# A four-layer graph network on one core: layer norms by bn_stats, resident buffers cleared by GpSimd

## The diff under test

In the setup GpSimd, and no longer VectorE, clears `sums` and `aux` and writes -1e9 into four rows of `aux`. Every layer norm of the first-table and node phases takes mean and variance by `bn_stats` and `bn_aggr`, one block of 128 features at a time, instead of two reductions, a subtraction and ScalarE's squares. In the first-table phase and the first node phase ScalarE applies the norm and the clipping in one activation for each block (`norm_relu`); in the second and third node phase VectorE applies it by seven `tensor_scalar` operations. In the first node phase GpSimd adds the bias of the inner layer norm to the loaded x, and VectorE centres, scales and adds in seven `scalar_tensor_tensor` operations each. The tile `new` gets a second buffer.

```diff
@@ -278,19 +278,24 @@
                             ins = pe.matmul(ptile[:, c], vb[:, 2 + j, :], ind[:, j, c], start=(j == 0), stop=(j == 1))
                     ins.then_inc(mmd, 1)
+            @block.gpsimd
+            def _(pool):
+                g = nc.gpsimd
+                g.memset(aux[:], 0.0).then_inc(cleared, 1)
+                pool.wait_ge(cleared, 1)
+                g.memset(aux[0:H, :], -1e9)
+                g.memset(sums[:], 0.0).then_inc(cleared, 1)
+
             @block.vector
             def _(dve):
                 v = nc.vector
                 c = Chain(dve, chain)
-                v.memset(sums[:], 0.0)
-                v.memset(aux[:], 0.0)
                 v.memset(ones[:], 1.0)
                 v.memset(epsc[:], EPS)
                 v.memset(st[:], 0.0)
                 v.memset(hi[:], 0.0)
                 c(v.memset(lo[:], 0.0))
-                c(v.memset(aux[0:H, :], -1e9))
                 dve.wait_ge(loaded, 64)
                 c(v.tensor_copy(dstf[:], dsti[:]))
...
@@ -491,32 +496,40 @@
     turn(None, (STEPS - 1, 1))
-def norm_vector(nc, dve, c, ev, it, k, xin, xc, sq, s, squaring=None, rooting=None):
+def norm_vector(nc, dve, c, ev, it, k, x, stats, mv, s, meanwhile=None, centre=None):
     v = nc.vector
-    c(v.tensor_reduce(s[:, 0:BATCH], xin, AX, ALU.add))
-    c(v.tensor_scalar(s[:, 8:8 + BATCH], s[:, 0:BATCH], -1.0 / D, None, ALU.mult))
-    v.tensor_tensor(xc, xin, s[:, 8:8 + BATCH].unsqueeze(2).to_broadcast([P, BATCH, D]), ALU.add).then_inc(ev["centred"].sem, 1)
-    if squaring:
-        squaring()
-
-    ev["squared"].wait(dve, it, k)
-    v.tensor_reduce(s[:, 16:16 + BATCH], sq, AX, ALU.add).then_inc(ev["varied"].sem, 1)
-    if rooting:
-        rooting()
-
+    dve.nop(nofuse=True)
+    for b in range(BATCH):
+        ins = v.bn_stats(stats[:, b, :], x[:, b, :])
+    c(ins)
+    dve.nop(nofuse=True)
+    for b in range(BATCH):
+        ins = v.bn_aggr(mv[:, b, :], stats[:, b, :])
+    ins.then_inc(ev["varied"].sem, 1)
+    if centre:
+        ev["varied"].wait(dve, it, k)
+        centre()
+    if meanwhile:
+        meanwhile()
     ev["rooted"].wait(dve, it, k)
-    c(v.reciprocal(s[:, 32:32 + BATCH], s[:, 24:24 + BATCH]))
-    c(v.tensor_tensor(xc, xc, s[:, 32:32 + BATCH].unsqueeze(2).to_broadcast([P, BATCH, D]), ALU.mult))
-
-
-def norm_scalar(nc, act, ev, it, k, xc, sq, s, epsc):
-
-    ev["centred"].wait(act, it, k)
-    nc.scalar.activation(sq, xc, ACT.Square).then_inc(ev["squared"].sem, 1)
+    c(v.reciprocal(s[:, 8:8 + BATCH], s[:, 0:BATCH]))
+    return v.scalar_tensor_tensor(out=s[:, 16:16 + BATCH], in0=mv[:, :, 0], scalar=-1.0, in1=s[:, 8:8 + BATCH],
+                                  op0=ALU.mult, op1=ALU.mult)
+
+
+def root_scalar(nc, act, ev, it, k, mv, s, epsc):
+
     ev["varied"].wait(act, it, k)
-    nc.scalar.activation(s[:, 24:24 + BATCH], s[:, 16:16 + BATCH], ACT.Sqrt, bias=epsc[:], scale=1.0 / D).then_inc(ev["rooted"].sem, 1)
+    nc.scalar.activation(s[:, 0:BATCH], mv[:, :, 1], ACT.Sqrt, bias=epsc[:]).then_inc(ev["rooted"].sem, 1)
+
+
+def norm_relu(nc, out, x, s):
+
+    for b in range(BATCH):
+        ins = nc.scalar.activation(out[:, b, :], x[:, b, :], ACT.Relu, scale=s[:, 8 + b:9 + b], bias=s[:, 16 + b:17 + b])
+    return ins
 def blocks_of(table, it):
...
@@ -629,7 +643,7 @@
                 with pool.Fori(0, STEPS // 2) as half:
                     i = half * 2
                     for r in range(2):
-                        ev["centred"].wait(pool, i + r - 2)
+                        ev["normed"].wait(pool, i + r - 2)
                         ev["ef_mm"].wait(pool, i + r - 2)
                         pool.nop(nofuse=True)
...
@@ -688,10 +702,13 @@
             @block.scalar
             def _(act):
-                for n in ("squared", "rooted", "copied", "ef_out"):
+                for n in ("rooted", "normed", "copied", "ef_out"):
                     ev[n].start(act)
-                with in_one_block(nc, act, STEPS) as it:
-                    norm_scalar(nc, act, ev, it, 1, xc[:], sq[:], s, epsc)
+                def each(it, r):
+                    root_scalar(nc, act, ev, it, 1, mv, s, epsc)
+                    ev["ready"].wait(act, it)
+                    ev["turned"].wait(act, it - 1)
+                    norm_relu(nc, xc, xin[:, r], s).then_inc(ev["normed"].sem, 1)
                     ev["ef_mm"].wait(act, it)
                     act.nop(nofuse=True)
                     nc.scalar.activation(efw[:, ds(it * (EC * G * H), EC * G * H)], pe_[:, 0:EC * G * H], ACT.Copy)\
...
@@ -744,13 +765,13 @@
                     if now:
                         it, r = now
-                        n = Chain(dve, nchain, it * 4)
+                        n = Chain(dve, nchain, it * 2)
                         dve.wait_ge(xl[r], (it - r) * 8 + 16)
-                        ev["turned"].wait(dve, it - 1)
-                        norm_vector(nc, dve, n, ev, it, 1, xin[:, r], xc[:], sq[:], s, rows, parts)
-                        assert n.n == 4
-                        v.tensor_single_scalar(xc[:], xc[:], 0.0, ALU.max).then_inc(ev["normed"].sem, 1)
+                        ev["normed"].wait(dve, it - 1)
+                        norm_vector(nc, dve, n, ev, it, 1, xin[:, r], stats, mv, s, rows).then_inc(ev["ready"].sem, 1)
+                        parts()
+                        assert n.n == 2
                         f = Chain(dve, fchain, it * TERMS)
                         dve.wait_ge(rawl[r], (it - r) * 8 + 16)
...
@@ -1509,10 +1530,12 @@
+        stats = sb("stats", [P, BATCH, 6])
+        mv = sb("mv", [P, 2, BATCH, 2])
         nrm = sb("nrm", [P, BATCH, D])
-        sq = sb("sq", [P, BATCH, D])
-        s = sb("s", [P, 40])
-        new = sb("new", [P, BATCH, D])
+        s = sb("s", [P, 48])
+        s1 = sb("s1", [P, 48])
+        new = sb("new", [P, 2, BATCH, D])
         gm = sb("gm", [P, BC])
         dens = sb("dens", [68, BC])
         rden = sb("rden", [P, BATCH, H])
...
@@ -1558,7 +1581,20 @@
             @block.gpsimd
             def _(pool):
-                load_blocks(nc, pool, ((xold, xin, xl),), ev["xnew_"])
+                if layer == 0:
+                    with pool.Fori(0, STEPS // 2) as half:
+                        i = half * 2
+                        for r in range(2):
+                            ev["xnew_"].wait(pool, i + r - 2)
+                            pool.nop(nofuse=True)
+                            pool.dma_start(xin[:, r], blocks_of(xold, i + r)).then_inc(xl[r], 16)
+                            pool.wait_ge(xl[r], i * 8 + 16)
+                            pool.wait_ge(loaded, 32)
+                            pool.nop(nofuse=True)
+                            nc.gpsimd.tensor_tensor(xin[:, r], xin[:, r], row[:, 1, :].unsqueeze(1).to_broadcast([P, BATCH, D]), ALU.add)\
+                                .then_inc(biased, 1)
+                else:
+                    load_blocks(nc, pool, ((xold, xin, xl),), ev["xnew_"])
             @block.tensor
             def _(pe):
...
@@ -1623,35 +1659,29 @@
                         keep_turned(STEPS - 2)
                     if last:
                         lt, lr = last
+                        root_scalar(nc, act, ev, lt, 1, mv[:, 0], s1 if layer == 0 else s, epsc)
                         if layer == 0:
-                            norm_scalar(nc, act, ev, lt, 1, xc[:], sq[:], s, epsc)
-                            norm_scalar(nc, act, ev, lt, 2, nrm[:], sq[:], s, epsc)
+                            root_scalar(nc, act, ev, lt, 2, mv[:, 1], s, epsc)
+                    if now and layer < 2:
+
+                        ev["pre"].wait(act, it)
+                        ev["xnew_"].wait(act, it - 2)
+                        if layer == 0:
+                            a.activation(new[:, r], new[:, r], ACT.Gelu).then_inc(ev["act_"].sem, 1)
                         else:
-                            ev["centred"].wait(act, lt)
-                            a.activation(sq[:], nrm[:], ACT.Square).then_inc(ev["squared"].sem, 1)
-                    if now and layer < 2:
-
-                        ev["pre"].wait(act, it)
-                        ev["xnew_"].wait(act, it - 1)
-                        if layer == 0:
-                            a.activation(new[:], new[:], ACT.Gelu).then_inc(ev["act_"].sem, 1)
-                        else:
-                            a.activation(new[:], xc[:], ACT.Gelu_apprx_tanh).then_inc(ev["act_"].sem, 1)
+                            a.activation(new[:, r], xc[:], ACT.Gelu_apprx_tanh).then_inc(ev["act_"].sem, 1)
                     if last:
-                        if layer > 0:
-                            ev["varied"].wait(act, lt)
-                            a.activation(s[:, 24:24 + BATCH], s[:, 16:16 + BATCH], ACT.Sqrt, bias=epsc[:], scale=1.0 / D)\
-                                .then_inc(ev["rooted"].sem, 1)
-
-                        ev["normed"].wait(act, lt)
+                        ev["ready"].wait(act, lt)
```

(75 more changed lines are left out.)

## The program it belongs to

```python
def _layernorm(x):                      # over the 128 features of a node, eps 1e-5
    mu = jnp.mean(x, axis=-1, keepdims=True)
    var = jnp.mean(jnp.square(x - mu), axis=-1, keepdims=True)
    return (x - mu) * rsqrt(var + 1e-5)
h = relu(_layernorm(x));  x = x + L0(h)   # attention; ends with layernorm(gelu(out)) * scale + bias
h = relu(_layernorm(x));  x = x + L1(h)   # weighted sum of neighbours, gelu, @ W.T + b, gelu
h = relu(_layernorm(x));  x = x + L2(h)   # tensor product of neighbours with edge harmonics
h = relu(_layernorm(x));  x = x + L3(h)   # mean of neighbours, two products, batch norm
return x
```

## The kernel as it stood

| what | value |
| --- | --- |
| time, median of 3 (lowest to highest) | 9728.78 us (9722.61 to 9732.77) |
| the profiled execution's own time | 9719.44 us |
| its span in the profile | 9717.8 us |
| busy share of PE, DVE, ACT, POOL | 54%, 59%, 25%, 66% |
| last operation of setup on VectorE | 74.33 us, first operation of the next phase on VectorE 78.32 us |
| first-table phase, first to last copy into `t_row` | 108.6 to 289.8 us |
| first node phase, first to last write of `n_new` by VectorE | 2656.0 to 2900.6 us |
| second node phase, first to last Gelu into `n_new` | 5052.9 to 5210.0 us |
| DVE reciprocal of 128x7 in the node phases, mean of 56 | 199 ns |
| PE matmul of the first-table phase for the edge features, 30 in a step | 4.0 or 6.5 us |

### Profiler output for the unedited kernel

One profiled execution on the slowest core, in us unless ns is written; L12 is line 12 of the kernel. 1 busy time (PEld: TensorE's weight loads), 2 busy tenths in 40 slices (PEclk: granted clock), 3 DMA queues, 4 the chain that ended last, 5 costly groups with the idle time before them and its releaser, 6 DMA issues. The chain is left out here.

```text
span 9717.8 us, 147376 instructions
## 1 busy us (share of the span) xinstructions
PE 5268.0 (54%) x37721; PEld 4671.2 (48%) x38033; DVE 5689.1 (59%) x17391; ACT 2464.3 (25%) x7923; POOL 6412.7 (66%) x6773
## 2 busy tenths in 40 slices
PE   5677777777613333333333777777774333333334
PEld 4555555555512333333333777777773333333333
DVE  7899999999873222222236888888885222222223
ACT  2466666666540000000013333333332000000001
POOL 1566666666506777777753777777772777777774
PEclk7899999999955555555656888888886555555556
DMA  5222222222222222222223222222223222222223
GB/s 166 78 48 49 49 49 49 49 49 49 43 68 58 53 53 53 53 53 53 53 62 85 59 60 59 59 59 60 59 59 97 53 53 53 53 53 53 53 53 104
DMA packets 485150, 587.44 MB, mean 60 GB/s; under 512 B 234979, under 2 KB 363559, under 8 KB 485069
## 3 DMA queue, kind: packets, MB, share of 16 engines
q0 software_dynamic: 227104, 500.09, 20.2%
q1 hardware_dynamic: 257742, 86.41, 3.5%
q10 hardware_dynamic: 224, 0.10, 0.0%
HBM read 520.64 MB, written 65.45 MB: 60 GB/s over the span
## 5 line engine op out<-in xcount | busy, mean ns | idle before, releaser
L466 POOL DMA_INDIRECT s_rows<-table,s_slots x3328 | 3159.5, 949 | 1112.1 <-issue 1005.1
L1308 PE MATMUL s_pagg<-s_hot,s_rows 128*128 128x128 f32 x6656 | 1545.7, 426 | 2703.7 <-DMA s_rows<-table,s_slots 2703.7
L1308 PEld LDWEIGHTS s_pagg<-s_hot,s_rows 128*128 128x128 f32 x6656 | 1439.5, 328 | 2809.9 <-issue 2809.9
L466 POOL DMA_INDIRECT a_rows<-table,a_slots x1664 | 1580.1, 950 | 775.6 <-issue 475.8
L466 POOL DMA_INDIRECT p_rows<-table,p_slots x1664 | 1580.5, 950 | 556.3 <-issue 506.5
L1292 DVE TENSOR_TENSOR sums<-sums,s_pagg 128x128 f32 x416 | 120.2, 289 | 2804.1 <-PE s_pagg L1308 2804.1
L1477 PE MATMUL p_pagg<-p_hot,p_prod 128*128 128x128 f32 (+1 forms) x9984 | 1452.9, 318 | 546.7 <-issue 488.2
L1477 PEld LDWEIGHTS p_pagg<-p_hot,p_prod 128*128 128x128 f32 (+1 forms) x9984 | 1418.1, 221 | 581.7 <-issue 581.7
L1077 DVE TENSOR_REDUCE a_tmax<-a_pz 128x4 f32<-128x512 f32 x1664 | 1138.7, 689 | 14.6 <-PE a_pz L887 5.6
L887 PE MATMUL a_pz<-a_partsT,a_pick 96*128 96x128 bf16 x6656 | 690.7, 229 | 160.2 <-DVE a_tmax L1077 108.5
L884 PE MATMUL a_pz<-a_ident,a_far 128*128 128x512 bf16 x1353 | 549.7, 406 | 221.5 <-DVE a_tmax L1077 128.5
(11 more groups left out here) (270 smaller groups left out, 7684.4 us busy)
## 6 DMA issues: line engine op xcount, KB each, us to landing
s_rows<-table,s_slots POOLq DMA_INDIRECT x3328
a_rows<-table,a_slots POOLq DMA_INDIRECT x1664
p_rows<-table,p_slots POOLq DMA_INDIRECT x1664
x<-n_xout SPq DMA_DIRECT2D x42, 448.0 KB
table<-n_hout SPq DMA_DIRECT2D x42, 448.0 KB
t_eft<-in_ef POOLq DMA_DIRECT2D x14, 960.0 KB
shx<-t_fac SPq DMA_DIRECT2D x14, 960.0 KB, 3.9
p_fac<-shx SPq DMA_DIRECT2D x208, 64.0 KB
```

Of the source, the lines that this page charges most:

```text
L466: g.indirect_dma_start(rows[:, r, t, 0:width], None, table, bass.IndirectOffsetOnAxis(slots[:, r * G + t:r * G + t + 1], 0)).then_inc(land ...
L1308: ins = pe.matmul(pagg[:, q, 0:P], rows[:, r, t, :], hot[:, q, t, :], start=(t == 0), stop=(t == G - 1))
```

## Timing with the edit

Run time went down by 1.0%.

The changed kernel takes 9629.99 us, median of 4 (9626.21 to 9637.17), against 9730.08 us (9722.61 to 9732.77): a ratio of 0.9900, 95% interval 0.9888 to 0.9912. The forecast was 9652 us in a range of 9610 to 9698.

What follows compares the result with a forecast made beforehand. Layer-norm stages were taken as chains between VectorE, ScalarE and the stores, a small part of the span, with the gathers untouched. 9728.8 - 33 - 40 - 7 + 15 - 14 gave about 9650; predicted 9652 us, between 9610 and 9698.

Steps and rivals of the forecast that it cites:

- the setup: Setup: without VectorE's three memsets it ends about 33 us earlier, if GpSimd clears about as fast.
- the first node phase: First node phase: a step falls from 19.7 us to 16.8, 40 us for 14 steps.
- the third node phase: Third node phase: split scaling behind the add that waits for stores costs about +1.1 us a step, +15 us in all.
- The short operations in the first node phase: Norms there: seven bn_stats cost 7 x 0.28 us, seven bn_aggr about 7 x 0.2 us, replacing passes and the squares' round trip.
- The first-table phase: First-table phase: VectorE loses some 2 us a step, but TensorE is nearly full; 1 us a step counted, -14 us.
- the second node phase: Second node phase: it hides a table load and pays for the split pass, -7 us.

## Afterwards

### Why the prediction was right, and where its terms were wrong

**The outcome.** The kernel became 100 us faster (9730.1 to 9630.0 us), and the main cause is the first node phase: with that phase alone put back as it was, the kernel took 9691.3 us, 61 us more.

In 14 steps VectorE's busy time fell from 202 to 145 us, 4.1 us a step, and the steps shortened by 4.8 us, from 19.6 to 14.8. The timeline of one step, 19.66 us before and 15.15 us in the changed kernel, shows where. Three passes ahead of the add are gone from the path, 3.5 us: scaling by the root and by the factor went into the seven scalar_tensor_tensor, and the bias went to GpSimd. The bias alone is 1.2 us of this: with it back on VectorE the phase's 13 intervals took 16.0 us more. The second norm's statistics take 2.1 us instead of 4.7, since bn_stats and bn_aggr replace three passes and a wait of 1.0 us for ScalarE's squares.

On the other side the add is 0.8 us longer as seven operations, and the first norm's stretch 0.7 us. There VectorE waits for TensorE, which waits for ScalarE, and ScalarE's seven activations take 2.79 us where one took 0.93. So VectorE does not carry the whole step: its second-norm scaling, which is gone too, lay beside ScalarE's table load and Gelu, and this part stayed as long (2.6 and 2.7 us). Only the bias was put back alone; the other parts are read from the two timelines.

The sum came out near, 9652 us against 9630, and that is in part luck, because three terms were off to different sides: the setup gave 16 us less than forecast, the first node phase 22 us more, and the third node phase lost 11 us less.

**The short operations in the first node phase: mechanism right, term too small (40 us, measured 62).** The forecast priced seven bn_stats at 7 x 0.28 us and seven bn_aggr at 7 x 0.2 us, and came to steps of 16.8 us. They took 1.45 and 0.58 us, 2.03 us a norm and not 3.4. In the second norm, which is on the path, that is 1.3 us a step or 19 us in all, most of the 22 us; the step's sum was not written out in the forecast, so the rest cannot be placed. It had no term for ScalarE's seven activations in place of one. The mean duration of one bn_stats in the profile is indeed 0.275 us, but they start about every 0.2 us. When every norm of this phase took its statistics a second time, the phase grew by 25 us in 14 steps; full durations would have made it 57 us. The same run shows which of them count: behind the second norm they lengthen the step, behind the first they fill a wait for TensorE of 1.98 us.

The Trainium skill, VectorE: DVE Perf Modes, section Two Vector instructions with no wait between them, has a Vector instruction start before the earlier ones have finished unless it is held; the overlap in this trace agrees with that.

**The setup: half of the term (33 us, measured 17).** The forecast took VectorE's 31.9 us of memsets out and put nothing in. GpSimd's memsets were as fast as supposed (10.7 to 11.5 us each), but while they ran, a VectorE cast took 5.83 us instead of 1.03, a tensor_scalar 11.44 us instead of 1.03 and a tiny cast 2.50 us instead of 0.17: 17.5 us. With ScalarE doing the clears instead, all three took their old times and the setup ended at 43.2 us: 17 us earlier than with GpSimd, and 34.5 us earlier than before the change, which is what the forecast expected. The kernel took 9609.6 us with that, but the kernel before took 9721.9 us beside it and not 9730.1. With VectorE clearing it took 9643.4 us, and the setup ended at 78.5 us. The step that failed is the silent one, that work given to another engine runs free beside what stays.

The Trainium skill, SBUF — State Buffer, section Who interferes with whom, says that cast and tensor_scalar can run in a mode on two ports, one pair of which belongs to GpSimd too, and that whoever starts first keeps the other out for the whole instruction, while a reduction never contends and tensor_tensor only with a GpSimd instruction that reads. This case's trace agrees: those two forms, at 1,672 columns in 1.03 us, are the ones held, and tensor_tensor and tensor_reduce, at 1.90 us, are not. Where the page ties the wait to the one instruction that is running, the measurement says more: with the clears split in memsets of about 1 us, a cast of 0.17 us waited 14.89 us, past some fourteen of them. The same page says that ScalarE waits on nobody; the clears on ScalarE took 10.76 us each beside VectorE's work, and agree.

**The third node phase: the loss was named, its size was not (+15 us, measured +2.4 in the phase's 13 intervals).** Seven tensor_scalar took 1.94 us where one pass took 1.09 us, and stand on the path behind the add that waits for the stores. But the stores came in sooner: from their issue to the add 4.85 us instead of 5.54. The split scaling also puts 0.9 us more between the next load's issue, which follows the add, and the stores, so that the load was 2.7 us ahead of them instead of 1.7 and crossed them less. With the load issued 0.5 us ahead, the same distance was 6.79 us and the steps 10.6 us instead of 9.0. The load that the add itself needs had landed over 1 us before it there, so this wait is for the stores. So the forecast added a delay to a chain whose largest member, the stores, depends on that very delay.

**The first-table phase and the second node phase: near the forecast.** The first-table phase gave 11 us in the two traces compared, forecast 14, and the second node phase 5 us, forecast 7. Seven traces of the changed first-table phase spread from 206.7 to 216.9 us, against 224.1 us before, so its gain is between 7 and 17 us. VectorE's busy time fell there by 42 us, 3 us a step, but it came to wait for TensorE's projections, 18.5 us in 10 waits where it was 1.9 us in 2 before, so that its own savings were not all to be had. In the second node phase the forecast's mechanism shows in the timeline: before, a table load of 1.28 us stood between the last activation for the store and ScalarE's copy of the sums; now the copy follows at once, and both table loads of a step run while TensorE works. That holds in every second step, of 11.3 us; in the others the Gelu's load waits for VectorE and stays on the path, and the step takes 12.7 us. With 0.85 us for the split scaling on the other side, the steps took 11.75 us on average instead of 12.08. VectorE's waits for the projections, before and in the changed kernel:

```profile
DVE t_row L730 <- PE t_pw L683: 1.9, 2, 1.5
```

```profile
DVE t_row L751 <- PE t_pw L697: 18.5, 10, 4.8
```

**What stays open.** The attention phase took 2347 to 2356 us in eight traces, whatever was edited elsewhere. Its 9 us are as large as the smaller terms here, so those are read from phases of the trace and not from the time of the whole. What makes it, and the first-table phase, vary is not known. The two profiled executions differ by 82 us and the medians by 100, so 18 us of the gain stand in no phase.

### What to carry to other kernels

Price a row of short operations on one engine by the time that a row of them takes in a trace, not by the mean of one; here the single durations gave too much, 3.4 us for 2.03. Look also at what the step waits for while they run: beside another engine's work they cost nothing. Before work moves to GpSimd, look at what VectorE does at that moment: if it is casts or tensor_scalars on SBUF, ScalarE may be the better place, as it was here by 17 us of setup. When a chain contains a DMA, ask what the new order does to the other DMAs that cross it before adding an engine's microsecond to the step.

### What the runs showed of the hardware

- A VectorE cast or tensor_scalar of the kind that takes 1,672 columns in 1.03 us, where a tensor_tensor takes 1.90 us, and GpSimd's memset exclude each other: eleven memsets of 1,152 columns lasted 12.77 us beside a cast and a tensor_scalar of 1.03 us each, against 10.66 us for the same clear in one piece.
- GpSimd with more memsets queued can keep a VectorE cast out over many of them, 14.89 us in one case, though two others got in between pieces within 0.2 and 0.8 us of their own time.
- Seven bn_stats of 128 columns take 1.45 us at a mean duration of 0.275 us, seven bn_aggr 0.58 us at 0.154 us. On ScalarE seven activations with a scale and a bias for each row take 2.79 us at 0.478 us each, an overlap of 0.09 us between neighbours. The Trainium skill, ScalarE: Activation LUTs, section What ACT_TABLE_LOAD costs, gives about 93 ns for that, and the trace agrees.
